# Twelve tiles of layer 0, instead of eight, contracted as three fp32r products, with the pair products cut into eleven chunks

## What was changed

Blocks 4, 5 and 6 (tiles 16 to 27), not only 5 and 6, are contracted as three fp32r products, so VectorE makes twelve low parts and not eight. The third chunk has three gathered fields and not four; the fourth becomes a chunk by itself, number 6, with its gather behind GpSimd's hold. The pair rows fall from 838 to 835. The last chunk's products (now `products(10)`) are moved behind the low part of tile 18, and the first piece of `weight_low` behind that of tile 19. SyncE's load of the later layer 0 weights waits for the three first gathers.

```diff
-ORDER = LOOKED_UP[:8] + GATHERED[:4] + LOOKED_UP[8:] + GATHERED[4:]
+ORDER = LOOKED_UP[:8] + GATHERED[:3] + LOOKED_UP[8:] + GATHERED[3:]
-SIZE = [4, 4, 4, 4, 4, 4, 5, 4, 3, 3]
+SIZE = [4, 4, 3, 4, 4, 4, 1, 5, 4, 3, 3]
-STARTS = [0, 96, 216, 336, 462, 588, 710]
-ENDS = [*STARTS[1:6], 712, len(PAIRS)]
+STARTS = [0, 80, 206, 332, 458, 584, 707]
+ENDS = [*STARTS[1:6], 708, len(PAIRS)]
-SPLIT = 5
+SPLIT = 4
@@ sync
+            sp.wait_ge(gathered[0], 16 * SIZE[FAR[0]])
             for dst, src in ((W0A, a["w0a"]), (W0B, a["w0b"])):
                 sp.dma_start(dst[:, FOLD1 * O:], src[:, FOLD1 * O:]).then_inc(w0_in, 16)
@@ vector: pick_sum
-                f = t if t < 8 else t + 4
+                f = t if t < 8 else t + SIZE[2]
@@ vector
             products(5)
+            products(6)
             dve.wait_ge(w0_in, 32)
             fold_w0(FOLD1, NBLK)
-            products(6)
+            products(7)
...
-            products(7)
             products(8)
             dve.wait_ge(w0h_ready, 1)
             nc.vector.tensor_tensor(W0L, W0_SPLIT, tile_of(PHf[:, 0], NT - 1)[:, 0:(NBLK - SPLIT) * O],
                                     ALU.subtract).then_inc(w0l_ready, 1)
             products(9)
-            weight_low(0, 0)
             for n in range(SPLIT_TILE, NT * NBLK):
                 z_rest(n)
-                if n - SPLIT_TILE in (0, 3, 6):
-                    weight_low(0, 1 + (n - SPLIT_TILE) // 3)
+                if n == SPLIT_TILE + 2:
+                    products(10)
+                if n in (19, 20, 23, 26):
+                    weight_low(0, (19, 20, 23, 26).index(n))
```

## What the kernel has to compute

```python
e = jnp.stack([tbl_f[ids[:, f]] for f in range(39)], axis=1)      # (1024, 39, 16)
prev = x = e
for k in range(3):
    h = prev.shape[1]
    z = jnp.einsum('bmd,bhd->bdmh', x, prev).reshape(b, D, m * h)
    t = jnp.einsum('bdc,co->bdo', z, ws[k]) + bs[k]
    t = jnp.transpose(t, (0, 2, 1))
    t = t / jnp.sqrt(jnp.sum(t * t, axis=(-2, -1), keepdims=True))
    logit.append(t); prev = t
z = jnp.sum(jnp.concatenate(logit, axis=1), axis=-1)
h = jnp.maximum(jnp.concatenate([z, dense_ctx], axis=1) @ W_top1 + b_top1, 0.0)
y = jnp.maximum(h @ W_top2 + b_top2, 0.0) @ W_top3
```

## Baseline

| what | value |
|---|---|
| time, median of 3 runs | 289.35 us |
| the profiled execution: its time, its span on the slowest core | 288.93 us, 286.8 us |
| busy share: TensorE matmul, VectorE, ScalarE, GpSimd | 97%, 88%, 80%, 80% |
| granted TensorE clock, all stretches from 10 us to 60 us | 1.00 |
| VectorE busy, 10 to 24 us | 13.64 of 14 us |
| one fp32 tile on TensorE, turn and contraction (31.63 to 32.93 us) | 1.30 us |
| one fp32r tile on TensorE, turn and contraction (45.70 to 46.84 us) | 1.14 us |
| VectorE, start to next start: `products(9)`, `weight_low`, `z_rest` | 2.02, 1.36 to 1.45, 0.60 to 0.61 us |
| VectorE idle between 39.36 and 51.47 us | 0.74 + 0.61 + 0.19 us |
| TensorE idle between 24.17 and 51.0 us | none of over 0.1 us |
| last two gathers, start on GpSimd and span of the instruction | 32.11 us, 2.68 us; 35.06 us, 0.94 us |

### Profiler output for the unedited kernel

One profiled execution on the slowest core, in us unless ns is written; L12 is line 12 of the kernel. 1 busy time (PEld: TensorE's weight loads), 2 busy tenths in 40 slices (PEclk: granted clock), 3 DMA queues, 4 the chain that ended last, 5 costly groups with the idle time before them and its releaser, 6 DMA issues. The chain is left out here.

```text
span 286.8 us, 5067 instructions; the slowest of 8 cores (283.6 to 286.8 us)
## 1 busy us (share of the span) xinstructions
PE 278.0 (97%) x1322; PEld 224.9 (78%) x1322; DVE 252.0 (88%) x807; ACT 228.3 (80%) x783; POOL 230.1 (80%) x214
## 2 busy tenths in 40 slices
PE   8598999999999999999999999999999999999996
PEld 8564668788788888878888888878888888888885
DVE  5698468896998999999999889999988898889882
ACT  3527845898996989898888888888998888888822
POOL 4688800389979899999999999889899999999920
PEclk9999999999999999999999999999999999999999
DMA  6946016500000000000400000000000000000000
GB/s 143 256 138 183 3 32 209 140 0 2 0 2 1 2 0 1 1 2 8 181 2 2 0 0 5 1 0 0 3 1 0 0 3 1 0 0 2 2 0 0
DMA packets 4562, 9.53 MB, mean 33 GB/s; under 512 B 1251, under 2 KB 2341, under 8 KB 4534
## 3 DMA queue, kind: packets, MB, share of 16 engines
q1 hardware_dynamic: 3782, 8.98, 11.0%
q0 software_dynamic: 608, 0.16, 0.6%
q10 hardware_dynamic: 144, 0.08, 0.1%
HBM read 9.22 MB, written 0.00 MB: 32 GB/s over the span
## 5 line engine op out<-in xcount | busy, mean ns | idle before, releaser
L321 POOL TENSOR_TENSOR ARENA<-ARENA 128x512 f32<-128x512 f32 x188 | 199.8, 1092 | 16.9 <-ACT ARENA L473 12.1
L473 ACT ACTIVATE ARENA<-bank,emb 128x128 f32<-128x128 f32 x636 | 179.6, 383 | 20.5 <-PE bank L910 17.8
L717 DVE SCALAR_TENSOR_TENSOR ARENA<-bank,emb,ARENA 128x128 f32<-128x128 f32 x518 | 149.6, 346 | 3.7 <-PE bank L910 1.6
L908 PE MATMUL bank<-WH,PH 128*128 128x512 f32 x320 | 125.8, 393 | 0.5 <-DVE ARENA L717 0.5
L910 PE MATMUL bank<-WH,PL 128*128 128x512 f32 x320 | 123.5, 386 | 0.0
L909 PE MATMUL bank<-WL,PH 128*128 128x512 f32 x320 | 122.8, 384 | 0.0
L908 PEld LDWEIGHTS bank<-WH,PH 128*128 128x128 f32 x320 | 60.1, 188 | 14.2 <-DVE ARENA L717 1.7
L910 PEld LDWEIGHTS bank<-WH,PL 128*128 128x128 f32 x320 | 60.0, 188 | 12.3
L909 PEld LDWEIGHTS bank<-WL,PH 128*128 128x128 f32 x320 | 60.2, 188 | 11.0
L304 POOL DMA_INDIRECT emb<-in_tbl,idx x19 | 26.4, 1387 | 9.2 <-issue 4.6
L717 DVE SCALAR_TENSOR_TENSOR ARENA<-bank,emb,ZERO 128x128 f32<-128x128 f32 x64 | 19.5, 348 | 8.9 <-PE bank L910 8.8
(11 more groups left out here) (104 smaller groups left out, 172.4 us busy)
## 6 DMA issues: line engine op xcount, KB each, us to landing
ARENA<-in_w SPq DMA_DIRECT2D x8, 624.0 KB, 4.6
ARENA<-in_near SPq DMA_DIRECT2D x4, 256.0 KB
ARENA<-in_wt SPq DMA_DIRECT2D x1, 768.0 KB
ARENA<-in_wt SPq DMA_DIRECT2D x1, 512.0 KB
ARENA<-in_near SPq DMA_DIRECT2D x1, 320.0 KB
ARENA<-in_w0a SPq DMA_DIRECT2D x1, 320.0 KB
ARENA<-in_w0b SPq DMA_DIRECT2D x1, 320.0 KB
emb<-in_tbl,idx POOLq DMA_INDIRECT x19
```

What stands on the lines that cost most here:

```text
L321: return nc.gpsimd.tensor_tensor(dst, one, two, ALU.add)
L473: ins = nc.scalar.activation(V[:, v % NV, O * i:O * i + O], U[place(g) % NRING][:, O * i:O * i + O], ACT.Copy, scale=X[:, m, u % D:u % D + 1])
L717: nc.vector.scalar_tensor_tensor(dst, U[place(g) % NRING][:, O * i:O * i + O], X[:, m, u % D:u % D + 1], ZERO[:] if fresh else accD[:, u % ...
L908: nc.tensor.matmul(dst, PH[:, k, d, :], WH[:, k, cols], start=True, stop=False)
```

## Expected

The prediction took VectorE, through `finish0`, to set layer 1's first matmul: `finish0` 1.3 us later, less an early gain of some 0.35 us, made about 0.9 us later, hence 290.2 us, between 288.8 and 291.3.

## Measured

Run time went up by 2.5%.

The kernel became slower: 296.54 us in the median of four runs (294.85 to 297.75) against 289.04 us (288.15 to 289.58) before, a ratio of 1.0252 with an interval of 1.018 to 1.0323. The difference of the medians is 7.5 us, where 0.9 us was forecast, and outside the range given.

The account below looks back on a forecast made before the run.

Parts of the forecast that it names:

- Up to about 20 us VectorE is the limit: Start of layer 0: VectorE's products set the pace; the first turn of tile 4 starts when `products(4)` is done.
- an early gain of some 0.35 us: Before `products(4)` ends: smaller early chunks save VectorE 0.35 us; `products(6)` takes it back only after tile 4 has started.
- 304 elements: Work that smaller early chunks were to save VectorE before `products(4)` ends, priced at 0.35 us.
- `finish0` starts 1.3 us later: End of layer 0 on VectorE: 51.47 + 2.23 + 0.61 - 1.54 = 52.77 us, from later last products and added low parts.
- the rest of the queue: VectorE behind the last products: the old queue with one more low part (0.61 us), less 1.54 us of idle time.
- the 1.54 us of idle time that disappears: VectorE's queue behind the last products: idle time of 1.54 us vanishes, subtracted from the delay of `finish0`.
- The sum, 0.9 us later: Whole kernel: `finish0` 1.3 us later less the early 0.35 us gives about 0.9 us later, hence 290.2 us.
- TensorE's 0.6 us does not arrive: TensorE in layer 0: four fp32r tiles at 1.14 instead of 1.30 us save about 0.6 us, but VectorE sets the end.
- The strongest way to slower: Last gather lands near 40.0 us, last products 0.8 us later than forecast: about 291.1 us; over 0.5% slower had chance 0.25.

## Looking back

### Why the prediction was wrong

**The main cause of the measured 7.5 us.** On two of the eight cores, the second and fourth of one die, TensorE's turned tiles of the first two blocks reach ScalarE late, with a wait of up to 8.19 us in one piece; TensorE then also runs part of the way at half clock. These two cores end at 293.3 and 294.0 us, while the other six end at 284.1 to 285.4 us, as before, and the slowest core is the time. Slowest core against slowest core, layer 1's first matmul comes 7.1 us later (52.41 to 59.49 us): VectorE starts on the first lookup bank 2.0 us sooner (9.47 to 7.51 us), takes 6.1 us longer from there to the copy of tile 8 (17.17 to 23.27 us), and 2.9 us longer from that copy to the matmul (25.77 to 28.71 us).

What sets this off is narrowed down, not found. It is not the twelve fp32r tiles: with eight low parts in the old order and the rest of the change, the kernel still took 294.65 us, 1.0223 of the time before. Two other parts of the change go with it. The pair products' cut into eleven chunks, with their gather order and block edges but with four gathers ahead of GpSimd's hold (its wait for the second lookup bank, with the other gathers behind it), took 292.21 us (ratio 1.0107, interval 1.003 to 1.0184) and made the same two cores late. And the old ten chunks, with three gathers ahead of the hold in place of four, made them late too (292.0 to 298.8 us, where the other die's cores took 286.9 to 289.7 us), in a kernel of 297.61 us that also waited for the fourth gather on every core. So the new cut is not needed for it, and neither are three gathers; how the 2.5% divides is not shown: putting the fourth gather back ahead of the hold gave 0.6% with twelve low parts and 1.2% with eight (there without SyncE's new wait, which did nothing alone), and going back to eight low parts some 0.3%, all with intervals that overlap.

**"Up to about 20 us VectorE is the limit", with an early gain of some 0.35 us.** The step that failed. The prediction let the first tiles follow VectorE's products, on whichever core is slowest, and put ScalarE's wait for turned tiles at nothing. On core 3, the slowest, VectorE had finished `products(4)` at 17.70 us, and tile 4 was copied at 26.20 us. From the copy of tile 0 to that of tile 8 this core took 17.9 us, where an undisturbed one takes 9.4 us. On the undisturbed cores the gain came, 0.37 us at tile 4's copy, and was gone at tile 8's: TensorE waited 0.87 us for the single-field chunk's products. The prediction saw that this chunk takes the gain back once tile 4 has started, and still took it off at the end. Its 304 elements were also short: the five chunks up to `products(4)` lose 368.

**The warning that the trace of before held.** On the slowest core before, ScalarE's copies of tiles 3, 4 and 5 looked like this (start, duration, engine, line, idle time and releaser):

```profile
18.07 0.58 ACT L416 COPY ARENA<-bank 96x512 f32<-96x512 f32 x1 [1.44 <-remote]
22.57 0.58 ACT L416 COPY ARENA<-bank 120x512 f32<-120x512 f32 x1 [3.91 <-PE bank L785]
24.07 0.59 ACT L416 COPY ARENA<-bank 120x512 f32<-120x512 f32 x1 [0.91 <-remote]
```

An undisturbed core of the same run copied its tiles in pairs and fours, at the pace that the core was assumed to keep:

```profile
13.07 2.04 ACT L416 COPY ARENA<-bank 96x512 f32<-96x512 f32 x4 [1.14 <-PE bank L785]
18.80 1.07 ACT L416 COPY ARENA<-bank 120x512 f32<-120x512 f32 x2 [3.68 <-PE bank L785]
```

Even the first lookup bank came late there, on VectorE's rows of core 1 and of core 4:

```profile
9.47 0.69 DVE L548 TENSOR_TENSOR ARENA<-bank,MASK 128x512 f32<-128x512 f32 x1 [2.05 <-PE bank L835]
...
7.45 0.69 DVE L548 TENSOR_TENSOR ARENA<-bank,MASK 128x512 f32<-128x512 f32 x1
```

So the slowest core was already late by a few microseconds before the change, with "remote" as releaser; the prediction read its rows from that core without setting them beside another. In all kernels with four gathers ahead of the hold the first bank is late in this way, at 8.6 to 9.9 us on all four cores of that die; with three ahead it comes at 6.9 to 8.5 us on every core, and the lateness shows only later, on the turned tiles.

**"`finish0` starts 1.3 us later", from four more low parts and the later last products.** The mechanism held, and the size nearly. From the copy of tile 8 to layer 1's first matmul core 4, undisturbed in both kernels, took 27.08 us before (22.18 to 49.26) and 28.05 us after (22.95 to 51.00): 1.0 us against the predicted 1.3. The last products do run behind tile 18's low part, without a wait for their gather. The term that was too large is the rest of the queue: from the start of the last products to `finish0` it took 12.88 us, where the forecast adds up to 13.20 us. Most of the difference may lie in the 1.54 us of idle time that disappears: back-to-back records overlap by 0.09 us, so each of the three gaps was worth that much more (an estimate, 0.27 us).

**The sum, 0.9 us later.** On two cores that were undisturbed in both kernels the total came out, by luck: the early gain did not last and the later `finish0` cost 0.3 us less than forecast, and the two misses cancel. From the first lookup bank's masking on VectorE to layer 1's first matmul core 4 took 41.81 us before (7.45 to 49.26) and 42.82 us after (8.18 to 51.00), and core 6 also 1.0 us more. Cores 5 and 7, whose first copies had come 1.3 to 1.4 us later than core 4's by this measure before, ended at the same 42.8 us, 0.3 to 0.4 us sooner than before. The sum missed the time because two other cores set the time.

**"TensorE's 0.6 us does not arrive."** The forecast that four faster tiles on TensorE shorten nothing, as VectorE ends last, agrees with these rows: layer 1's first matmul still follows VectorE's `finish0`, 0.95 us after its start on an undisturbed core and 0.93 us on a late one. No run tested it by itself.

**The strongest way to slower, one more gather behind GpSimd's hold and so a last gather that lands late.** It did not occur: the last products follow the low part before them without a wait, on an undisturbed core at 36.64 us and on a late one at 45.68 us. The kernel became slower in another way than the one that was named.

**What was ruled out on the way.** SyncE's new wait for the three first gathers: without it 295.34 us, and alone in the kernel before 288.60 us. The core's own loads of layer 1's weights: held back until block 1 was turned, 295.07 us, with a wait of 6.82 us for tile 4 while that core's DMA moved 4 to 12 GB/s. The block edges alone in the kernel before: 289.21 us. The start of the turns: with TensorE held until the third lookup sum, 296.10 us. The clock as first cause: with the chunks alone the late core had a granted clock of 1.00 from 12 to 24 us, and in that time ScalarE had waited 2.38 us for tile 3 and most of its 5.35 us for tile 4. In another place the clock did cost as much by itself: in an execution with the block edges alone, a core of the other die without late results ran at half clock from 15.6 to 25.8 us and took 289.4 us, its neighbours 283.8 to 284.5 us. In the change it follows the lateness and, by the records of core 3, adds at most 2.8 of the 9.0 us by which a late core of the change starts layer 1 behind an undisturbed one. The Trainium skill, in "TensorE: Matmul & The Clock Gate", section "What's actually happening", describes a clock that is low by default and that activity raises; the trace agrees so far that half clock is granted on the late core of the change from 19.3 to 22.7 us and from 26.1 to 33.0 us, each time after TensorE had stood waiting.

**What stays open.** Whether the late results are TensorE working more slowly than its records and its granted clock say, or its signals travelling late, cannot be told from these rows, and neither can what in the chunks or the gathers sets it off. Only TensorE's results are late: in the first 40 us of core 3 the recorded rises of the semaphores of VectorE, ScalarE and GpSimd follow the recorded ends of their instructions within 0.02 us, those of TensorE up to 6.7 us behind. And it marks a die: in all eleven profiled executions the cores of the die on which TensorE's results come late have 2309 to 2476 recorded semaphore rises, those of the other die 2698 to 2749. So a cause in the recording itself is a rival that no run here tests, as every execution was recorded with spans and clocks of its cores. Neighbouring cores of the die, whose traffic changes with the same chunk order, were not varied: every kernel ran alike on all eight cores.

### What to carry to other kernels

Where the metric is the slowest of several cores, list the spans of all cores first, and take the path of the slowest core apart against that of an undisturbed one before a change is priced: here the loss of 7.5 us was on two cores, and two cores that kept their pace in both kernels took only 1.0 us longer. An idle time with the releaser "remote", ahead of a copy whose matmul had long been recorded as done, was there before the change and grew with it; here that cost more than all the terms on the path. Whether such a wait foretells a loss in another kernel is not shown. And a change of several parts should be tried in its parts: the one that gave it its name was worth some 0.3%, and a run that undoes one part does not price it alone while another part can bring on the same loss.

### What the runs showed of the hardware that had not been expected

- A turned tile can reach ScalarE long after TensorE's record of the turn: on core 3 after the change, turns recorded as done by 22.49 us at the latest, copy at 26.20 us; with the chunks alone, four tiles turned in 20.88 to 22.79 us and the first of them copied at 25.15 us.
- The late copies come in steps: 15.93 to 17.43 us and 26.20 to 27.71 us after, 25.15 to 26.64 us with the chunks alone, 22.57 to 24.07 us before. All four are 1.49 to 1.51 us, where an undisturbed core copies four tiles in 2.04 us.
- It falls mostly on the second and fourth core of one die, in the profiled run of the change at 293.3 and 294.0 us beside 284.1 to 285.4 us: cores 1 and 3 there and in two sets of experiments, cores 5 and 7 in the set with 294.4 and 291.5 us (each set ran on another chip). The die's other two cores can have it in smaller size: with the change and four gathers ahead of the hold, core 0 copied tile 4 at 22.18 us, core 4 of the other die at 18.50 us.
- TensorE's lookup results are late on the same die: before, VectorE started on the first bank at 8.75 to 9.76 us on cores 0 to 3 and at 7.44 to 7.81 us on cores 4 to 7.
- It is there at a granted clock of 1.00. The Trainium skill warns in "TensorE: Matmul & The Clock Gate", section "Seeing it yourself", that the recorded clock events can be unreliable; here the granted clock and the pace of the tiles disagree (with the chunks alone, 1.00 from 12 to 24 us, and waits of 2.38 and 5.35 us for tiles 3 and 4), but which of clock record and signal is at fault is not shown.
